# A deformable convolution's last slice in both halves of the array, and a spectral mixing's columns transformed two ahead

**Trace summary.** The page is one execution under the profiler, slowest core; times in us unless marked ns, Lnnn a source line. Parts: engine busy times, 40 slices in busy tenths (PEclk is TensorE's granted clock), DMA queues, the critical chain, the costliest instruction groups (busy, mean ns, idle before and its releaser), DMA issues. The chain is left out here.

```text
span 2262.4 us, 67603 instructions
## 1 busy us (share of the span) xinstructions
PE 2044.3 (90%) x28293; PEld 1609.1 (71%) x28293; DVE 1330.7 (59%) x2000; ACT 919.3 (41%) x1765; POOL 119.8 (5%) x98
## 2 busy tenths in 40 slices
PE   5799999999999999999999997987888777888888
PEld 2577677677677677677776775986676666677688
DVE  4686686686686686686685771663344334433434
ACT  2454544544544554554554543532222222222243
POOL 3100100100100100100010000000000000000000
PEclk9899999999999999999999999999999999998999
DMA  5253343343244244244243331749999999999988
GB/s 177 62 141 90 86 136 96 79 136 102 74 136 107 69 136 112 64 136 113 62 112 105 74 87 60 277 168 402 408 418 417 415 415 414 414 414 406 409 336 330
DMA packets 112645, 463.57 MB, mean 205 GB/s; under 512 B 12784, under 2 KB 46832, under 8 KB 63728
## 3 DMA queue, kind: packets, MB, share of 16 engines
q1 hardware_dynamic: 110064, 442.55, 56.2%
q0 software_dynamic: 2304, 16.78, 1.8%
HBM read 408.68 MB, written 50.59 MB: 203 GB/s over the span
## 5 line engine op out<-in xcount | busy, mean ns | idle before, releaser
L337 ACT ACTIVATE samp<-turn_ps 128x512 f32<-128x512 f32 x624 | 347.4, 597 | 243.7 <-PE turn_ps L656 243.6
L483 DVE TENSOR_TENSOR outer<-rowh,near 128x768 f32<-128x768 f32 (+1 forms) x448 | 348.7, 838 | 143.3 <-PE turn_ps L656 143.3
L1284 PE MATMUL l_ps<-pool,xin 128*16 128x128 f32 x8192 | 277.1, 281 | 128.1 <-DMA pool<-wspec 109.4
L656 PEld LDWEIGHTS turn_ps<-table_ident,outer 128*128 128x128 f32 x2496 | 288.7, 142 | 135.8 <-issue 103.5
L602 PE MATMUL v_ps<-samp,patch 64*64 64x144 f32 x9248 | 345.1, 286 | 27.3 <-DVE val L450 11.6
L307 ACT ACTIVATE val<-v_ps 128x432 f32<-128x432 f32 (+2 forms) x432 | 212.7, 499 | 374.2 <-PE v_ps L602 369.9
L602 PEld LDWEIGHTS v_ps<-samp,patch 64*64 64x64 f32 x9248 | 288.7, 133 | 87.3 <-issue 83.5
L656 PE MATMUL turn_ps<-table_ident,outer 128*128 128x128 f32 x2496 | 340.6, 275 | 4.9 <-ACT samp L337 4.6
L1284 PEld LDWEIGHTS l_ps<-pool,xin 128*16 128x16 f32 x8192 | 212.5, 99 | 177.0 <-DMA pool<-wspec 113.3
L450 DVE COPY val<-v_ps 128x432 f32<-128x432 f32 (+1 forms) x384 | 218.8, 581 | 97.6 <-PE v_ps L602 81.7
L672 PE MATMUL conv_ps<-val,wcv 128*128 128x384 f32 (+1 forms) x768 | 270.4, 433 | 0.0
(11 more groups left out here) (102 smaller groups left out, 2038.4 us busy)
## 6 DMA issues: line engine op xcount, KB each, us to landing
pool<-wspec SPq DMA_DIRECT2D x256, 1024.0 KB, 8.7
patch<-xn_scratch SPq DMA_DIRECT2D x272, 256.0 KB, 4.6
band<-x SPq DMA_DIRECT2D x64, 256.0 KB, 2.7
xn_scratch<-stage SPq DMA_DIRECT2D x64, 256.0 KB, 4.9
x_scratch<-band SPq DMA_DIRECT2D x64, 256.0 KB, 4.9
xin<-x_scratch SPq DMA_DIRECT2D x15, 1024.0 KB, 7.1
xraw<-x SPq DMA_DIRECT2D x7, 2048.0 KB, 8.3
pool<-x_scratch SPq DMA_DIRECT2D x12, 1024.0 KB, 9.0
```

The costliest lines, as they stand in the source:

```text
L337: act.activation(samp[:, :, 4 * k:4 * k + 4, 2 * (k % 3):2 * (k % 3) + W], turn_ps[bank(i, k)][:].rearrange("p (g r c) -> p g r c", g=DG, ...
L483: return dve.tensor_tensor(dst, rows[:, :, :, None].to_broadcast([128, n, WIN, WIN]), cols[:, :, None, :].to_broadcast([128, n, WIN, WIN]) ...
L656: ins = pe.transpose(turn_ps[bank(i, k)][:, 256 * g + 128 * j:256 * g + 128 * j + 128], src, ident[:])
L1284: ins = pe.matmul(m_ps[n % 2][32 * j:32 * j + 2 * B, q * C:(q + 1) * C], xs[n % 2][:, k, (1 - r) * B:(3 - r) * B], wt[:, k % (NB // 2), r, :],
```

**Old kernel.**

| | before |
|---|---|
| median of three runs | 2270.97 us (2261.84 to 2276.69) |
| the profiled execution's own time | 2264.16 us |
| its span | 2262.4 us, 67603 instructions |
| TensorE busy (matmuls; weight loads) | 2044.3 us (90%); 1609.1 us (71%) |
| VectorE busy | 1330.7 us (59%) |
| ScalarE busy | 919.3 us (41%) |
| mean granted TensorE clock | 0.981 |
| DMA | 463.57 MB, mean 205 GB/s; 402 to 418 GB/s in the 28th to 38th of 40 slices of the span |

**Reference program.**

```python
# layer 0: deformable convolution, 3x3 taps, dilation 2, 2 offset groups
om = grouped_conv(xn, offset_w, offset_b)              # 2*27 maps: offsets y, x and mask per tap
val = bilinear_gather(xn, py, px) * 2 * sigmoid(mask)  # sampled at the shifted positions
x = x + einsum('bgckhw,ogck->bohw', val, weight)
# layer 1: spectral convolution
xf = rfft2(gn(x))                                      # 64 rows' modes x 32 columns' modes are used
top = einsum('bixy,ioxy->boxy', xf[:, :, :32, :32], w1)
bot = einsum('bixy,ioxy->boxy', xf[:, :, -32:, :32], w2)
x = x + irfft2(place(top, bot))
```

**Change tried.** The ninth slice's patches are now loaded into both halves of the partitions, and its 17 patches are shared out: patches 0 to 8 are sampled in the upper half of the array, 9 to 16 in the lower, in three groups of columns for each half where there were six for the upper alone. ScalarE copies the upper half's three groups and VectorE the lower half's. VectorE writes the ninth slice's weights for both halves (one more product for each of two rows of taps). The semaphore counts follow: 51 groups per image for all three counters.

In the mixing the columns of mode y + 2 are turned and transformed within mode y, where it was mode y + 1; the transform stands behind the fourth quarter, where it stood before it. Mode 1 is done behind the first quarter of mode 0. VectorE's copies move with them.

```diff
@@ -156,7 +156,11 @@
 
         def patches_loaded(b, t):
 
-            return 288 * b + min(64 * (t // 2 + 1), 288) if t % 2 == 0 else 256 * b + 64 * (t // 2 + 1)
+            return (320 if t % 2 == 0 else 256) * b + 64 * (t // 2 + 1)
+
+        def sampled(b, t):
+
+            return PRIME + 51 * b + min(6 * t + 6, 51)
 
         def all_images(eng, step):
             with eng.Fori(0, B - 2) as b:
@@ -203,11 +207,12 @@
                 for c in range(max(t - 1, 0), min(t, NCH - 1) + 1):
                     sp.wait_ge(s_xs[c % 4], PRIME + 16 * (2 * b + c // 4 + 1))
                 sp.sem_inc(s_pass_sp, 1)
-                for h in range(1 if t == TILES - 1 else 2):
+                for h in range(2):
+                    at = 8 * t if t == TILES - 1 else 8 * t + 4 * h
                     for d in range(2):
                         dst = patch[t % 2][64 * h + d:64 * h + 64:2, 1 - d:NPATCH - d, :]
                         sp.dma_start(dst.rearrange("p j c -> p (j c)"),
-                                     xnt[8 * t + 4 * h:8 * t + 4 * h + 8].rearrange("w r k c -> (w r) (k c)")).then_inc(s_patch[t % 2], 16)
+                                     xnt[at:at + 8].rearrange("w r k c -> (w r) (k c)")).then_inc(s_patch[t % 2], 16)
 
             def store_turned(n, c):
 
@@ -224,7 +229,7 @@
                 sp.dma_start(xraw[:], x[bass.ds(n, 1), :, :].rearrange("a c p -> c (a p)")).then_inc(s_x, 16)
 
             def step(b, t, prep, ahead):
-                sp.wait_ge(s_smp, PRIME + 54 * b + 6 * t + 6)
+                sp.wait_ge(s_smp, sampled(b, t))
                 sp.sem_inc(s_pass_sp, 1)
                 if t < 7:
                     load_patch(b, t + 2)
@@ -301,9 +306,9 @@
 
                 k0 = 3 if t == TILES - 1 else 0
                 act.wait_ge(s_conv, PRIME + NCH * b + max(t - 1, 0))
-                for g in range(GROUPS):
+                for g in range(3 if t == TILES - 1 else GROUPS):
                     n = min(12, PC - 12 * g)
-                    act.wait_ge(s_smp, PRIME + 54 * b + 6 * t + g + 1)
+                    act.wait_ge(s_smp, PRIME + 51 * b + 6 * t + g + 1)
                     act.activation(val[t % 2][:, k0:, 0:4, 12 * g:12 * g + n],
                                    v_ps[0][g % 2][:, 0:432].rearrange("p (k r c) -> p k r c", r=4, c=12)[:, k0:, :, 0:n], ACT.Identity).then_inc(s_v0, 1)
 
@@ -365,7 +370,7 @@
 
             def step(b, t, prep, ahead):
                 upper_values(b, t)
-                act.wait_ge(s_smp, PRIME + 54 * b + 6 * t + 6)
+                act.wait_ge(s_smp, sampled(b, t))
                 if prep and t == 0:
                     first_step(b)
                 elif prep and t == NCH:
@@ -444,9 +449,17 @@
 
             def lower_values(b, t):
                 dve.wait_ge(s_conv, PRIME + NCH * b + max(t - 1, 0))
+                if t == TILES - 1:
+                    for g in range(3):
+                        at = 12 * g + 36
+                        n = min(12, PC - at)
+                        dve.wait_ge(s_smp, PRIME + 51 * b + 6 * t + g + 1)
+                        dve.tensor_copy(val[t % 2][:, 3:, 0:4, at:at + n],
+                                        v_ps[1][g % 2][:, 0:432].rearrange("p (k r c) -> p k r c", r=4, c=12)[:, 3:, :, 0:n]).then_inc(s_v1, 1)
+                    return
                 for g in range(GROUPS):
                     n = min(12, PC - 12 * g)
-                    dve.wait_ge(s_smp, PRIME + 54 * b + 6 * t + g + 1)
+                    dve.wait_ge(s_smp, PRIME + 51 * b + 6 * t + g + 1)
                     dve.tensor_copy(val[t % 2][:, :, 4:8, 12 * g:12 * g + n],
                                     v_ps[1][g % 2][:, 0:432].rearrange("p (k r c) -> p k r c", r=4, c=12)[:, :, :, 0:n]).then_inc(s_v1, 1)
 
@@ -498,12 +511,12 @@
                         product(i, ky, 0, 0, ky, 2)
                     ins = product(i, ky, 2 - ky, 1, 0, 2)
                 if i > 0 and ky > 0:
-                    ins = product(i - 1, ky, 4 - ky, 0, 0, ky)
+                    for h in range(2 if i == NCH else 1):
+                        ins = product(i - 1, ky, 4 - ky, h, 0, ky)
                 ins.then_inc(s_out[ky], 1)
 
             def step(b, t, prep, ahead):
-                if t < NCH:
-                    lower_values(b, t)
+                lower_values(b, t)
                 if ahead and t == NCH:
                     moments(b + 2)
                 if ahead and 4 <= t < NCH:
@@ -586,22 +599,24 @@
                 pe.wait_ge(s_patch[t % 2], PRIME + patches_loaded(b, t))
                 last = t == TILES - 1
                 k0 = 12 if last else 0
-                for j in range(NPATCH):
-                    g, slot = j // 3, j % 3
+                for i in range(9 if last else NPATCH):
+                    g, slot = i // 3, i % 3
                     if slot == 0:
                         if g == 1 and mapped:
                             pe.wait_ge(s_cp, PRIME + 4 * (2 * b + 2 + t))
                             pe.wait_ge(s_sig, PRIME + 4 * (2 * b + 2 + t))
-                        pe.wait_ge(s_v0, PRIME + 54 * b + 6 * t + g - 1)
-                        if not last:
-                            pe.wait_ge(s_v1, PRIME + 48 * b + 6 * t + g - 1)
+                        pe.wait_ge(s_v0, PRIME + 51 * b + max(6 * t + g - 1, 0))
+                        pe.wait_ge(s_v1, PRIME + 51 * b + max(6 * t + g - 1, 0))
                         pe.sem_inc(s_pass_pe, 1)
-                    for h in range(1 if last else 2):
+                    for h in range(2):
+                        j = i + 9 * h if last else i
+                        if j == NPATCH:
+                            continue
                         for d in range(DG):
                             out = v_ps[h][g % 2][CG * d:CG * (d + 1), 0:432].rearrange("p (r c) -> p r c", c=12)
                             ins = pe.matmul(out[:, k0:, 4 * slot:4 * slot + 4], patch[t % 2][64 * h:64 * h + 64, j, CG * d:CG * (d + 1)],
                                             samp[64 * h:64 * h + 64, d, k0:, 4 * j:4 * j + 4], start=True, stop=True)
-                    if slot == 2 or j == NPATCH - 1:
+                    if slot == 2 or i == NPATCH - 1:
                         ins.then_inc(s_smp, 1)
 
             def maps_tap(n, q, k):
@@ -663,8 +678,8 @@
                 cols = slice(2 * (k % 3), 2 * (k % 3) + W)
                 if k == 0:
                     pe.wait_ge(s_band, PRIME + NCH * b + m)
-                    pe.wait_ge(s_v0, PRIME + 54 * b + 6 * m + 12)
-                    pe.wait_ge(s_v1, PRIME + 48 * b + 6 * m + 6)
+                    pe.wait_ge(s_v0, PRIME + 51 * b + min(6 * m + 12, 51))
+                    pe.wait_ge(s_v1, PRIME + 51 * b + (51 if m == NCH - 1 else 6 * m + 6))
                 if k < 3:
                     ins = pe.matmul(out, wcv[:, k, :], val[i][:, k, :, cols], start=(k == 0), stop=False)
                 else:
@@ -684,8 +699,8 @@
                 pe.matmul(x_ps[:, 1:2], group[:], gs[:, 2:3], start=True, stop=True).then_inc(s_pg, 1)
 
             def sampled_copied(b, t):
-                pe.wait_ge(s_v0, PRIME + 54 * b + 6 * t + 6)
-                pe.wait_ge(s_v1, PRIME + 48 * b + min(6 * t + 6, 48))
+                pe.wait_ge(s_v0, sampled(b, t))
+                pe.wait_ge(s_v1, sampled(b, t))
                 pe.sem_inc(s_pass_pe, 1)
 
             def first_step(b):
@@ -1244,15 +1259,20 @@
             operand(0, 0)
             for y in range(KY):
                 operand(y, 1)
+                if y == 0:
+                    columns_copied(1)
+                elif y + 1 < KY:
+                    spectra_copied(y + 1)
                 mixed(y, 0)
+                if y == 0:
+                    spectra_copied(1)
                 operand(y, 2)
                 mixed(y, 1)
-                if y + 1 < KY:
-                    columns_copied(y + 1)
+                if y + 2 < KY:
+                    columns_copied(y + 2)
                 operand(y, 3)
                 mixed(y, 2)
                 if y + 1 < KY:
-                    spectra_copied(y + 1)
                     operand(y + 1, 0)
                 mixed(y, 3)
 
@@ -1289,10 +1309,10 @@
             def turn_columns(y):
 
                 for f in range(2):
-                    if y >= 2:
-                        pe.wait_ge(s_ce, NK * (y - 1) - 1 + f)
-                    elif y == 1:
-                        pe.wait_ge(s_fe, f + 1)
+                    if y >= 3:
+                        pe.wait_ge(s_ce, NK * (y - 2) - 1 + f)
+                    elif y >= 1:
+                        pe.wait_ge(s_fe, 2 * (y - 1) + f + 1)
                     for b in range(4 * f, 4 * f + 4):
                         ins = pe.transpose(y_ps[f][:, 128 * (b % 4):128 * (b % 4) + 128], slots[:, b, :, y], ident[:])
                     ins.then_inc(s_ft, 1)
@@ -1300,10 +1320,10 @@
             def transform_columns(y):
                 for f in range(2):
                     pe.wait_ge(s_fe, 2 * y + f + 1)
```

(23 more changed lines are left out.)

**Estimate beforehand.** TensorE was taken to set the first layer's end and DMA weight transfers to fill the mixing. From 2270.97 us, 13 us (ninth slice) and 1 us (mixing) were taken off: 2257 us, between 2244 and 2270.

**After the run.** New time over old: 0.9876, so faster.

| | before | after |
|---|---|---|
| median (runs) | 2271.47 us (6; 2261.84 to 2276.69) | 2241.47 us (6; 2238.19 to 2246.75) |
| ratio of the times, 95% interval | | 0.9876, 0.9849 to 0.9903 |
| the profiled execution; its span | 2264.16 us; 2262.4 us | 2242.29 us; 2240.5 us |
| TensorE busy, VectorE, ScalarE | 2044.3, 1330.7, 919.3 us | 2029.9, 1344.8, 910.1 us |
| instructions | 67603 | 67295 |

The kernel became 30 us faster, more than twice what was forecast. So the two traces differ by 22 us where the medians differ by 30.

What follows compares the result with a forecast made beforehand.

Steps and rivals of the forecast that it cites:

- the case of over 1% faster: Whole kernel: the outcome of being faster by over 1%, given chance 0.14, beside 0.80 for within 1% and 0.06 for slower.
- equal semaphore counts, put at nothing: First layer, loop over images: the prediction had no term for the semaphore counts, so no gain from them.
- the mixing, put at 1 us: Mixing: the order of TensorE's work changes, not its amount, and DMA engines are always busy; a gain of 1 us.
- The ninth slice in both halves of the array: First layer, last slice: 17 sampling steps become 9, 3.66 to 1.94 us; net 1.6 us per image, about 13 us for 8.
- for all of the time at 415 GB/s: Mixing: DMA engines busy for all of the time at 415 GB/s, TensorE for 62.4 of 80 us, waiting mostly for weights.
- only slack in front of the next weights: Mixing: the operand waits the earlier transform would remove, 20.3 us in 29 of them, are only slack before the next weights.
- The way to the other side: Mixing: weight buffers freed too late, 1 us of idle DMA in each of 32 steps, 32 us more, 2290 us; thought unlikely.

**Why the prediction was right in direction and too small.**

The forecast was 2257 us (2244 to 2270), 14 us less; 2241.47 was measured, 30 us less (ratio 0.9876, interval 0.9849 to 0.9903), which falls under the range and into the case of over 1% faster that had been given 0.14. The main cause of the gain is the first layer: with its part alone the kernel took 2249.94 us beside 2271.85 for the kernel before, 22 of the 30 us, and the mixing's new order alone took 2263.44, the other 8. Two terms of the sum failed: equal semaphore counts, put at nothing, gave 6 us or more within the first layer, and the mixing, put at 1 us, gave 8.

- **The ninth slice in both halves of the array: 13 us forecast, right.** Of the ninth slice's 17 patches the array now takes two at a time, in 9 steps; scaling 3.66 us by 9/17 gave 1.94 us; 2.07 was measured where it had been 3.66 (2.13 for 3.73 in the unrolled images), so 8 x 1.6 = 13 us. TensorE sets the pace along the slices, so it reached the end: the new kernel with its two counters made unequal again, which leaves this gain and the mixing's, took 2251.65 us, 20 less than the kernel before, and without the mixing's 8 that leaves 12. ScalarE and VectorE each copied half of the values in three groups, and within the ninth slice's sampling no copy is seen to hold TensorE by more than 0.2 us. The Trainium skill, on the page "TensorEngine Tiling (Array Packing)", section "PSUM Bottleneck", says that after packing the copies out of PSUM may become the limit and that both engines should do them. The trace agrees as far as it goes: with both engines at it, side by side (0.91 us on ScalarE and 0.93 us on VectorE for the first two of three copies), the copies were not the limit; one engine alone for both halves was not tried.

- **A term that was put at nothing: what the semaphores count.** The forecast has no term for the counts, 51 per image for both value counters where they had been 54 and 48. In the loop over images the two counts that TensorE waits for in front of each group depend on the image, and are computed by register instructions on TensorE's own queue. With the same factor and offset the program has one such instruction where it had two: in the old kernel with nothing but the counters made equal, 163 in the loop's body where it had 211. Each full slice's sampling went from 5.05 to 4.93 us there, as in the change, 48 x 0.12 = 5.8 us, and the trace was 6.4 us ahead at the end of the loop; in the new kernel with the counters made unequal (51 and 52) it went back to 5.05 us. In the unrolled images, where counts are constants, nothing moved (5.00 us in both kernels). The cause is shown, the size less so: by the timings equal counters alone gave the old kernel 11 us (7 to 15 by the interval), and unequal ones cost the new kernel 10. What of that lies beyond the 5.8 us of the full slices stays open in the main.

- **The sum of the first layer.** 13 and 6 us make up the 18.6 us by which the second layer starts earlier in the trace, but not to the microsecond: in image 7 the clock fell to 0.50 for about 3 us in the trace of the kernel after and not in that of the kernel before, and the same 88 instructions took 4.59 us for 3.19. Without this 20 us would have to be accounted for.

- **The mixing: 1 us forecast, 8 measured (4 to 12 by the interval).** The forecast had it that a new order of TensorE's work could win next to nothing: the DMA engines were busy "for all of the time at 415 GB/s", so that TensorE's waits for the operand (the transformed columns) "are only slack in front of the next weights". The step that failed is the first, that the transfers stood at their limit. A share of 1.01 is not a rate. In stretches of 1 us in which the share was at least 1.00, the transfers came in at 423 to 425 GB/s on average, against 408 and 412 over 600 us in traces of the old order: 3 to 4 per cent were still open, going by these stretches. With the new order 415 came in (425 in such stretches, so some is open still), and the time from the first of the 252 loads to the last was 637.3 to 638.4 us in three traces; in three of the old order it was 639.2, 645.5 and 647.8 (the last from an execution 6 us above the median of its kernel). The one trace that the forecast had to go by was the best of these. That the operand's waits by themselves are slack was not refuted: see the next point.

- **What in the mixing does it: neither step by itself.** With the transform only put behind the fourth quarter, one mode ahead as before, the kernel took 2274.17 us (2269.98 for the kernel before, ratio 1.0022): the operand came later still, its waits rose from about 30 to 62.7 us. With the transform only two modes ahead, in its old place, it took 2271.73 us (1.0006): the waits for the operand fell to about half, 15.3 us, but the block of inversion, transform and quarter stayed, and with it the falls of TensorE's clock, 0.97 on average as in the old order. Both together gave 6.5 to 8.0 us of operand waits, a clock of 0.99 to 1.00 and the gain. So transforming two ahead lets the transform stand behind the fourth quarter without making the operand late. The two theories, that the late operand alone or the block alone held the weight buffers, fell as single causes; by what way the two together slow the transfers was not shown.

- **The clock.** In the old place the granted clock fell to 0.50 for over 3 us after TensorE had run the block and then paused for 0.84 and 1.32 us, and the work that followed took 1.91 us for 1.07 and 3.04 us for 2.29. The Trainium skill, on the page "TensorE: Matmul & The Clock Gate", section "HAM oscillation — how this bites in real kernels", describes a loop in which each wait for data lets the clock drop, so that the next batch starts slow, and advises to order the loop so that TensorE keeps working. The trace agrees with a fall after waits, the last of them for weights, but not after each: with the transform behind the fourth quarter, pauses of 0.94 and 1.33 us passed at the full clock. How much of the 8 us is the half clock, and how much that buffers come free evenly, stays open: the one other kernel with the better clock had the operand later too. An estimate from the 41 runs of the kernel before: their times fall by 0.6 us for each 0.001 of mean clock (correlation -0.53), and the new order alone raised the mean clock by 0.007, from 0.981 to 0.988, which would go with 4 of the 8 us. That the one causes the other is not shown by it.

- **The way to the other side** (buffers freed too late, 2290 us) seems to have occurred in kind, in the kernel with the transform moved but not two ahead: there the kernel took 4 to 5 us more than the kernel before, not 32 (407 GB/s came in for 412).

**What to carry to other kernels.**

Where an engine that never pauses waits on several semaphores in a loop, look at what it has to compute for the counts: counters that grow by the same amount per turn let one register instruction serve both waits, and here that gave at least 6 us, with no other work changed. When a stage looks bound by transfers, compare its mean rate with the best rate in short stretches of the same trace before calling an engine's waits slack, and look at more than one trace, since a profiled execution can be one of the fast ones. A part of a change that seems idle alone (transforming earlier) may be what allows the other part to pay.

**What the hardware showed that was not expected.**

- A register instruction in front of a wait is not free on TensorE: a second one per group cost 0.12 us in a sampling of six groups, 20 ns each, seen as "issue" pauses of 0.33 to 0.34 us instead of 0.27 to 0.28. This is no price of an instruction in general: in images 6 and 7, whose counts are constants and whose groups have none, the same sampling took 5.00 us, more than the 4.93 with one.
- With the same number of products in the mixing, the granted clock over 600 us was 0.97 with the transform in front of the fourth quarter (four traces) and 0.99 to 1.00 behind it (four traces), so the place of one block decided how often the clock halved.
- The kernel with the better clock is not always the faster one: with the transform moved alone the clock was 0.99 and the rate 407 GB/s, the lowest of all.
